# Attention loop of a one-core language-model tower written anew: scores in halves, products two and four batches behind, router steps over seven batches, part of the normalising on POOL

**Profiler page.** How to read it: one execution, slowest core, us unless ns; L and a number is a source line. 1 busy time by engine, 2 the same in 40 slices (tenths; PEclk the granted TensorE clock), 3 DMA queues, 4 the chain that set the end, 5 groups by cost and what they waited for, 6 DMA issues and landing times.

```text
span 409.7 us, 9352 instructions
## 1 busy us (share of the span) xinstructions
PE 275.7 (67%) x2466; PEld 227.5 (56%) x2467; DVE 245.2 (60%) x839; ACT 173.2 (42%) x489; POOL 223.2 (54%) x271
## 2 busy tenths in 40 slices
PE   1918788877788683131007999899998989888600
PEld 1515455555555461020006988898898979877500
DVE  4572263658948958365003877777786767665236
ACT  2155455584573460500012655565565545443100
POOL 6036010010478476777751777777777777777700
PEclk9975789999898776555555999999999999999555
DMA  3799940000010010111959555643333333220086
GB/s 77 226 349 353 348 149 2 2 2 2 28 55 28 28 55 26 46 54 33 191 141 275 132 127 134 141 120 87 89 84 83 89 91 87 64 56 14 2 296 217
DMA packets 57976, 44.87 MB, mean 110 GB/s; under 512 B 9100, under 2 KB 53736, under 8 KB 57944
## 3 DMA queue, kind: packets, MB, share of 16 engines
q1 hardware_dynamic: 45706, 31.76, 28.8%
q0 software_dynamic: 6144, 8.56, 6.9%
q10 hardware_dynamic: 6094, 4.15, 3.5%
HBM read 30.46 MB, written 18.16 MB: 119 GB/s over the span
## 4 chain that ended last, share of the span: by engine, by line
PE 34%; DVE 21%; issue 13%; SPq 9%; DMA 8%; POOL 7%; ACT 6%; POOLq 0%; DVEq 0%; ACTq 0%
PE scores L802 5%; PE routed L812 4%; DVE stage_area L1268 4%; POOL expert_outputs L521 4%; PE context L812 4%; POOL dispatched_rows L496 4%; SPq L348 3%; SPq L354 3%; PE scores L795 3%; DVE h L1540 3%; DMA expert_outputs<-stage_area 3%; DMA stage_area<-dispatched_rows 2%; PE turned L802 2%; PE projected L802 2%; PE scores L654 2%
## 5 line engine op out<-in xcount | busy, mean ns | idle before, releaser
L521 POOL DMA_INDIRECT expert_outputs<-stage_area x128 | 125.8, 983 | 50.5 <-issue 27.8
L496 POOL DMA_INDIRECT dispatched_rows<-experts,pick_row x64 | 62.8, 981 | 48.2 <-DVE experts L1414 29.9
L1110 ACT ACTIVATE stage_area<-scores,stage_area 128x128 f32<-128x128 f32 x128 | 47.0, 367 | 66.9 <-PE scores L802 65.7
L795 PE MATMUL scores<-ident,stage_area 128*128 128x128 f32 x128 | 37.4, 292 | 36.4 <-DMA stage_area<-dispatched_rows 29.0
L1495 DVE COPY stage_area<-scores 128x128 f32<-128x128 f32 x128 | 36.1, 282 | 35.2 <-PE scores L795 35.1
L1103 ACT COPY stage_area<-experts 128x258 f32 x128 | 50.8, 398 | 8.6 <-DVE stage_area L1499 7.5
L802 PE MATMUL scores<-stage_area 128*128 128x128 f32 x256 | 54.1, 294 | 0.1
L802 PEld LDWEIGHTS scores<-stage_area 128*128 128x128 f32 x256 | 41.1, 200 | 1.1 <-issue 0.2
L795 PEld LDWEIGHTS scores<-ident,stage_area 128*128 128x128 f32 x128 | 18.5, 144 | 41.9 <-issue 32.1
L812 PE MATMUL routed<-experts,stage_area 128*128 x256 | 39.8, 278 | 0.4 <-issue 0.2
L812 PE MATMUL context<-experts,stage_area 128*128 x256 | 39.6, 278 | 0.1
(11 more groups left out here) (233 smaller groups left out, 518.7 us busy)
## 6 DMA issues: line engine op xcount, KB each, us to landing
experts<-in_L_ffn_W_dram SPq DMA_DIRECT2D x12, 1024.0 KB, 11.8
stage_area<-dispatched_rows SPq DMA_DIRECT2D x128, 66.0 KB
experts<-expert_outputs SPq DMA_DIRECT2D x4, 1024.0 KB, 9.1
dispatched_rows<-pad_rows SPq DMA_DIRECT2D x57, 66.0 KB, 4.3
experts<-in_L_ffn_W_dram ACTq DMA_DIRECT2D x2, 1024.0 KB, 8.0
expert_outputs<-stage_area POOLq DMA_INDIRECT x128, 2.2
experts<-in_L_ffn_W_dram SPq DMA_DIRECT2D x2, 896.0 KB, 11.2
dispatched_rows<-experts,pick_row POOLq DMA_INDIRECT x64, 2.3
```

The source lines that it names most:

```text
L496: nc.gpsimd.indirect_dma_start(x_rows, bass.IndirectOffsetOnAxis(ap=pick_row[:, c % 2, q, j:j + 1], axis=0), payload[:, c % 2, q, j, :], N ...
L521: nc.gpsimd.indirect_dma_start(y_rows, bass.IndirectOffsetOnAxis(ap=x_t[:, r, D:D + 1].bitcast(U32), axis=0), y_t[:, r, :], None, bounds_c ...
L795: nc.tensor.transpose(x_bank[r % 2][:, 0:128], x_t[:, r, 0:D], ident[:]).then_inc(s("xT_t_ps"), 1)
L1110: nc.scalar.activation(hT_t[:, r % 2, 0, :], h_bank[0][r % 2][:, 0:128], ACT.Relu, bias=w_now[:, r % W_BUFS, FF:FF + 1]).then_inc(s("hT0"), 1)
```

**Starting point.**

| what | us |
|---|---|
| median of three runs (413.32 to 417.10) | 416.98 |
| the profiled execution's own time | 411.47 |
| its span | 409.7 |
| busy in the span: PE, DVE, ACT, POOL | 275.7, 245.2, 173.2, 223.2 |
| first row maximum of batch 0 starts | 37.55 |
| first transfer of the first group starts | 106.78 |
| last transfer of the last group starts | 207.77 |
| last scatter of expert outputs starts | 386.14 |

**Computes.**

```python
h = tok_ref(x, ...)                       # embeddings, positions, layer norm
h = h + attn_ref(layernorm(h), ...)       # attention, output projection, layer norm
h = h + ffn_ref(layernorm(h), ...)        # two-level routed experts

# attn_ref
scores = einsum('bhtd,bhsd->bhts', Q, K) / scale
ctx = einsum('bhts,bhsd->bhtd', softmax(scores, axis=-1), V)
y = einsum('btd,ed->bte', ctx, W_o) + x
return layernorm(y) * ln_gamma + ln_beta

# ffn_ref
v1, i1 = top_k(xt @ g1, 2);  w1 = softmax(v1)
v2, i2 = top_k(einsum('td,gde->tge', xt, g2), 2);  w2 = softmax(v2)
h = relu(einsum('td,gedh->tgeh', xt, W1) + b1)
y = einsum('tgeh,gehd->tged', h, W2) + b2
out = sum over the picked groups and experts of w1 * w2 * y
```

**Modification.** The attention loop is rewritten. Batch n's scores are taken in two halves, each waiting for its own half of the exponentials of batch n-1. The context of batch n-1, its turning back for n-2 and the output projection of n-4 are done in step n. Queries and keys come from one bank, the keys without a zero-padded weight, and two masked copies on ACT take the place of the padded projection. The router's steps of a group are spread over steps n to n+6 from `HIDDEN_AT`, where they took five steps in all. POOL normalises the inputs from batch 4 on and does `hidden` for groups 0 and 1 ahead of its first dispatch. The combine weights move from POOL to DVE, and they and the bias products go ahead of the tile loop. PE gets 17 matmuls of its own ("spin") before the loop. The reciprocal of the pair weights becomes a logarithm and an exponential on ACT.

```diff
-    LATEST = B + 6
+    LATEST = B + 11
+    MOMENTS_AT = (7, 11, 15, 19)
+    HIDDEN_AT = (8, 12, 16, 20)
+    BY_POOL = (0, 1)
+    OUT_AFTER = 4
...
+        def moments_due(n):
+            return [c for c in range(RC) if MOMENTS_AT[c] == n]
+        def due(n, after):
+            return [c for c in range(RC) if HIDDEN_AT[c] + after == n]
+        ROWS, FIRST, SECOND, RANKS, PLACES = 2, 3, 4, 5, 6
...
-            pool.wait_ge(s("attn_norm_in"), 32)
+            for b in range(CH, 2 * CH):
+                normed_in(b)
+            add_beta(0)
+            for b in range(2 * CH, 3 * CH):
+                normed_in(b)
+            add_beta(1)
+            hidden(0)
+            for b in range(3 * CH, B):
+                normed_in(b)
+            add_beta(2)
+            add_beta(3)
+            hidden(1)
             for c in range(RC):
-                if c == 0:
-                    for k in range(3):
-                        add_beta(k)
-                if c == 1:
-                    add_beta(3)
                 dispatch(c)
-                if c < RC - 1:
-                    combine_weights(c)
-            combine_weights(RC - 1)
...
+            pe.wait_ge(s("max_set"), 1)
+            spin(10)
+            pe.wait_ge(s("h0_aggr"), CH)
+            spin(7)
...
+            def queries_keys(q):
+                ge(pe, "y", 2 * q - OUT_AFTER)
+                pe.wait_ge(s("xaT"), q + 1)
+                nc.tensor.matmul(PB[:, 0:256], w_q[:], xaT[:, :], start=True, stop=True)
+                nc.tensor.matmul(PB[:, 256:512], w_k[:], xaT[:, :], start=True, stop=True).then_inc(s("qk_ps"), 1)
...
-            def scores_for_max(b):
-                pe.wait_ge(s("kT"), b // 2 + 1)
-                ge(pe, "probs", 2 * b)
-                for i in range(HQ):
+            def scores_for_max(b, half):
+                pe.wait_ge(s("qk_here"), 3 * (b // 2 + 1))
+                ge(pe, "probs", 2 * b - 1 + half)
+                for i in (2 * half, 2 * half + 1):
                     ins = nc.tensor.matmul(scores[:, i, 0:256], queries_of(b, i), keys_of(b, i), start=True, stop=True)
                 ins.then_inc(s("scores"), 1)
...
+            def batch(n):                       # PE
+                if 0 <= n - OUT_AFTER < B:
+                    out_proj(n - OUT_AFTER)
+                if n < B:
+                    scores_for_max(n, 0)
+                    scores_for_max(n, 1)
+                if 0 <= n - 2 < B:
+                    context_back(n - 2)
+                for c in due(n, RANKS):
+                    router_ranks(c)
+                for c in due(n, ROWS):
+                    router_rows(c)
+                if n < B and n % 2 == 0:
+                    values_turned(n // 2)
+                elif n < B - 1 and n % 2 == 1:
+                    queries_keys((n + 1) // 2)
+                if n < B:
+                    max_turned(n)
+                    scores_turned(n)
+                if 0 <= n - 1 < B:
+                    context(n - 1)
+                for c in due(n, ROWS):
+                    router_logits(c)
+                if 0 <= n - 2 < B:
+                    context_out(n - 2)
...
             def hidden_normed(c, lo, hi):
                 act.wait_ge(s("h1_moments"), c + 1)
                 if c > 1:
                     act.wait_ge(s(f"dispatched{c % 2}"), 16 * PICKS * sum(ROUTED[c % 2:c:2]))
-                for q in range(ROUTED[c]):
+                for q in range(lo, hi):
                     nc.scalar.activation(payload[:, c % 2, q, :, 0:D],
...
+            def batch(n):                       # ACT
+                if n < B:
+                    max_copy(n)
+                for c in due(n, ROWS):
+                    xfT_copy(c)
+                if n < B and n % 2 == 0:
+                    values_turned_copy(n // 2)
+                elif n < B - 1 and n % 2 == 1:
+                    queries_keys_copy((n + 1) // 2)
+                if n < B:
+                    exps(n, 0)
+                    exps(n, 1)
+                if 0 <= n - 1 < B:
+                    context_copy(n - 1)
+                if 0 <= n - 2 < B:
+                    cxT_copy(n - 2)
...
+                for c in due(n, RANKS):
+                    base_copy(c)
+                for c in due(n, 1):
+                    hidden_normed(c, 2, ROUTED[c])
+                for c in moments_due(n):
+                    first_guess(c, 0)
+                    if c not in BY_POOL:
+                        attention_normed(c)
+                for c in due(n, 0):
+                    first_guess(c, 1)
+                    hidden_normed(c, 0, 2)
+                for c in due(n, SECOND):
+                    gaps(c)
...
+            def batch(n):                       # DVE
+                if 0 <= n - OUT_AFTER < B:
+                    residual(n - OUT_AFTER)
+                if n < B:
+                    maxima(n, 0)
+                    maxima(n, 1)
+                if 0 <= n - 2 < B:
+                    normed_context(n - 2)
+                if 0 <= n - OUT_AFTER < B:
+                    residual_stats(n - OUT_AFTER)
+                for c in moments_due(n):
+                    attention_variances(c)
...
+                for c in due(n, RANKS):
+                    pair_weights(c)
+                    first_rows(c)
+                for c in due(n, PLACES):
+                    placing(c)
+                for c in due(n, FIRST):
+                    first_picks(c)
+                for c in due(n, SECOND):
+                    second_best(c)
+                    second_picks(c)
+                for c in due(n, 0):
+                    if c not in BY_POOL:
+                        hidden(c)
+                    hidden_moments(c)
...
+            for c in range(RC):                 # DVE, ahead of the tile loop
+                combine_weights(c)
+            for c in range(NCH):
+                biases(c)
```

More of the change, by code:

```diff
@@ L173, in tower_kernel @@
         cx = take([P, 2, D])
-        cxT = take([P, P])
+        cxT = take([P, 2, P])
         again()
@@ L461, in _, with normed_in @@
                                         ).then_inc(s("h0_here"), 1)
-            comb = Steps(pool, "combine_steps")
-            def add_beta(c):
-                pool.wait_ge(s("xa"), CH * (c + 1))
-                nc.gpsimd.tensor_tensor(some(h, c * CH, CH), some(h, c * CH, CH),
+            def normed_in(b):
+                pool.wait_ge(s("xa_moments"), 1 + [k for k, (lo, hi) in enumerate(IN_GROUPS) if lo <= b < hi][0])
+                ge(pool, "y", b - XA_RING + 1)
+                nc.gpsimd.tensor_scalar(xa[:, b % XA_RING, :], h[:, b, :], xa_rstd[:, b:b + 1], xa_shift[:, b:b + 1],
+                                        ALU.mult, ALU.add).then_inc(s("xa_later"), 1)
@@ L469, in add_beta @@
+            def add_beta(c):
+                pool.wait_ge(s("attn_norm_in"), 32)
+                if c == 0:
+                    pool.wait_ge(s("xa"), CH)
+                else:
+                    pool.wait_ge(s("xa_later"), CH * c)
+                nc.gpsimd.tensor_tensor(h[:, c * CH:(c + 1) * CH], h[:, c * CH:(c + 1) * CH],
                                         bet_a[:].unsqueeze(1).broadcast_to([P, CH, D]), ALU.add
                                         ).then_inc(s("beta_added"), 1)
[L472 to L489, removed]
@@ new lines, in hidden @@
+            def hidden(c):
+                n, rows = ROUTED[c], slice(FROM[c], FROM[c + 1])
+                pool.wait_ge(s("y_moments"), c + 1)
+                for q in range(n):
+                    nc.gpsimd.tensor_scalar(y[:, c % 2, q, :], y[:, c % 2, q, :], rstd_of[:, 0, q:q + 1],
+                                            shift[:, 0, q:q + 1], ALU.mult, ALU.add).then_inc(s("y_normed"), 1)
+                pool.wait_ge(s("y_normed"), FROM[c + 1])
+                nc.gpsimd.tensor_tensor(y[:, c % 2, 0:n, :], y[:, c % 2, 0:n, :],
+                                        gam_a[:].unsqueeze(1).broadcast_to([P, n, D]), ALU.mult).then_inc(s("y_scaled"), 1)
+                pool.wait_ge(s("y_scaled"), c + 1)
+                pool.wait_ge(s("beta_added"), c + 1)
+                nc.gpsimd.tensor_tensor(h[:, rows, :], h[:, rows, :], y[:, c % 2, 0:n, :], ALU.add
+                                        ).then_inc(s("h1_here"), 1)
@@ L528, in _ @@
         def _(pe):
[L530 to L543, removed]
             def positions(c):
@@ L565, in embedding, with spin @@
                 ins.then_inc(s("embedded"), CH)
+            def spin(n):
+                for i in range(n):
+                    nc.tensor.matmul(scores[:, 2, :], ones[:], ones[:].unsqueeze(1).broadcast_to([P, 4, P]), start=True,
+                                     stop=True)
+            pe.wait_ge(s("ident_ready"), 1)
             pe.wait_ge(s("pos_in"), 16)
@@ L572, in _ @@
             spread_codes(1)
+            pe.wait_ge(s("rcT_ready"), 2)
+            pe.wait_ge(s("w_T"), 1)
```

(141 more changed lines are left out.)

269 lines of the change are left out of this document (68 added, 201 removed).

**After the run.** Slower: a run takes 4.2% more time than it did.

The changed kernel takes 431.83 us (median of four runs, 431.71 to 432.08), against 416.6 us for the kernel before in the runs beside it: a ratio of 1.0425, 95% interval 1.0363 to 1.0486. It is slower. The profiled span grew from 409.7 to 430.3 us; the profiled run of before was one of its fastest (411.47 us), so the two spans lie 20.6 us apart and the two medians 15.2.

A forecast was written before the change was run, and what follows sets the result against it. The prediction took POOL's last transfer, ahead of the tile loop, to bound the kernel: 417 + 3 = 420 us. It predicted 419.5 us, 8 in 10 between 407 and 430, slower by over 1% 0.42.

The forecast's parts named there:

- The tile loop waits for the last transfer, and each group takes POOL about 20 us: POOL's sending before the tile loop: 16 transfers a group about 1.27 us apart; the change is worth what moves the last.
- A batch comes to 5.2 us, not under 4.8: Attention loop: halved scores and the narrower key product bring a plain batch from 5.70 to 5.2 us.
- From a start at 34 to 36 us, 14 x 5.2 + 4 gives the first transfer at 111 to 113 us: Attention loop to POOL's first transfer: first group placed in step 14; transfer at 111 to 113 us, against 106.78.
- the + 4: The 4 us added after 14 batches of 5.2 us to reach POOL's first transfer.
- POOL waits about 9 us twice, since the gap exponentials stand behind a write that waits for landing: POOL's sending: 2 us landing, 7 us writing, weights and placing each time; groups take 81 + 18 = 99 us.
- Combine weights and bias products lie in the shadow: 0: Combine weights and bias products, in the shadow of the sending before as after: worth 0.
- The strongest way to the other side: Attention loop and sending: first transfer at 103, last at 193, giving 402 us; faster by over 1% had 0.26.
- the 3 us forecast: Last transfer of the last group: starts at 210 to 212 us instead of 207.77, 3 us later.

**Why the prediction was wrong in size.**

**The main cause.** The rows of the last group are sent 20.2 us later (last transfer at 228.00 instead of 207.77 us), and that is the loss. Two things make it. The first transfer starts 24.55 us later, at 131.33 us instead of 106.78. And the sending, from first to last transfer, gave back only 4.3 us of that (96.7 us instead of 101.0), because on ACT the gap exponentials of a group stood behind a write that waits for transfers to land. With those exponentials moved ahead of it, and nothing else, the sending took 84.6 us, the last transfer started 13.35 us earlier (1.1 us of it at the first row maximum already) and the kernel took 418.4 us instead of 431.8. With the router's steps from the rows to the placing as close together as before, which also frees the exponentials, it took 418.6 us, and with `hidden` of the first two groups back on ACT and DVE besides 415.2 us, level with the kernel before (ratio 1.0002, 0.9949 to 1.0054). In that last kernel the first transfer still starts at 113.93 us, 7.2 us later than before; it has three of the five steps by which the placing moved, and no run took those back.

**The first transfer's 24.55 us, taken apart.** At the row maxima of batch 10 the new loop is 8.3 us ahead (98.77 against 107.09). Before, the first group was placed just ahead of that maximum, in step 9. Now it is placed in step 14, whose row maximum is four batches on, and those take 29.0 us (98.77 to 127.75). The placing comes 3.6 us after the maximum instead of 0.3 us ahead of it: 3.9 us more. -8.3 + 29.0 + 3.9 = 24.6.

**Point by point.**

- *The tile loop waits for the last transfer, and each group takes POOL about 20 us.* Held. The rest of the span after the last transfer is 202.3 us, before 201.9.
- *A batch comes to 5.2 us, not under 4.8.* Held for plain batches, which took 4.93 us. The reasons were read less well. PE's busy time before was 4.8 us a batch and not about 5.1, since 12 us hold 2.1 batches of 5.70; after, it is 4.4 us (17.55 us busy in the four plain steps). And DVE's wait of 2.60 to 4.00 us ahead of the row maxima did not go, it moved: 0.35 us there, and 2.37 us ahead of the sum of the output projection, so 2.7 us in a batch of 4.93.
- *From a start at 34 to 36 us, 14 x 5.2 + 4 gives the first transfer at 111 to 113 us.* This is the step that failed, by 19 us. The start was early (31.09) and the + 4 was right (3.6), but the 14 batches took 96.7 us, not 72.8: 6.9 us each. The rate of undisturbed batches was laid on steps that the trace of before already showed to be no such batches: there the first three took 21.8 us, 7.3 each (36.94 to 58.70), and four with router work 29.0 us, 7.3 each (78.06 to 107.09). The first three steps took 27.0 us instead of 15.6, 11.4 over. The seven steps with router work took 50.0 us instead of 36.4, 13.6 over. Only the four between ran as forecast (19.7 us). As an estimate after the fact from these rows, 35 + 3 x 7.3 + 4 x 5.2 + 7 x 7.3 + 4 gives a first transfer at 133 us, near the 131.33 measured.
- *POOL waits about 9 us twice, since the gap exponentials stand behind a write that waits for landing.* The mechanism held: 7.87 and 7.33 us, and moving the exponentials took the first to 0.40 and the second to 2.95. The four groups took 96.7 us from first to last transfer where 99 were forecast. The fault was to see this as a reason why little is gained, and to give it no price of its own beside the late start; it is worth about 12 us of the sending.
- *Combine weights and bias products lie in the shadow: 0.* Held, by the unchanged 202 us behind the last transfer.
- *The strongest way to the other side: 4.8 us a batch from 32 us on and halved waits give 402 us.* The start and the plain rate came about nearly so. It failed on the early batches, in which the granted clock was 0.58 in spite of the 17 matmuls ahead of the loop (before, without them, 0.69 in its first three steps), on the steps with router work, and on the waits, which were not halved. (The 7.3 us a batch that this way gave for before counted from the second half of the first maximum, at 37.55; from its first half, at 36.94, it is 7.4.)

The sign of the 3 us forecast was right, and 15 us were measured. In the traces the last transfer moved 20.2 us instead of 3, and the first transfer, 19 us later than forecast, accounts for all of the difference; the sending was 2 us shorter than forecast.

**What the early steps waited for** is seen in the trace after, but was not tried by a run. Timeline of the whole core after, between 48 and 53 us:

```profile
48.18 1.26 POOL L461 TENSOR_TENSOR h<-h,xfT 128x512 f32<-128x512 f32 x1 [7.39 <-ACT h L913]
...
49.52 1.26 POOL L464 TENSOR_TENSOR h<-h,xfT 128x512 f32<-128x512 f32 x1
...
50.76 1.73 POOL L471 TENSOR_SCALAR stage_area<-h,xa_rstd,xa_shift 128x128 f32<-128x128 f32 x4
...
51.78 0.66 PE L617 MATMUL projected<-ident,stage_area 128*128 128x128 f32 x2 [3.59 <-POOL stage_area L471]
...
52.69 0.27 ACT L941 COPY stage_area<-turned 128x128 f32<-128x128 f32 x1 [4.66 <-PE turned L663]
```

POOL scales another group of embeddings (L461, L464) before it normalises the inputs of batches 4 to 7 (L471). PE turns those inputs (L617) ahead of batch 2's own row maxima (L663) in its program, so batch 2 stands still behind batch 4's inputs. The granted clock was 0.58 from 31 to 58 us, so mostly at the 1.2 GHz level, with PE busy 19.2 of 27 us. An estimate from these rows: PE was busy 6.4 us a step and idle 2.6, where the four plain steps had 4.4 and 0.5, so the excess is about half longer work and half waiting. What lowered the clock, and what a run without the wait would take, stays open.

**What the steps with router work waited for** is in part known. With `hidden` on ACT and DVE the two steps that follow it took 6.2 and 4.9 us (row maxima at 83.98, 90.15 and 95.08) instead of 7.3 and 7.5, the next one 6.6 instead of 5.9, and the first transfer came 3.1 us earlier. On POOL that work is a longer chain: two of its operations over 128x512 take 1.27 us each, where DVE took 0.69. The Trainium skill (Trainium Architecture — The Big Picture, The five engines, in one table) has GpSimd at streaming elementwise work 2 times slower than DVE; this trace agrees, 1.27 against 0.69 us, a factor of 1.8.

**What to carry to other kernels.**

Find the serial resource that ends last (here POOL's 64 transfers, some 81 us of work) and ask of every change when that resource gets its first item and whether it idles between items; a faster loop in front of it is worth nothing if the first item leaves in a later step of that loop. When stages are moved against each other in a program of in-order engines, look in every step for a short instruction that someone waits for, standing behind one that waits for a transfer; swapping the two was worth about 12 us here. And a rate read from undisturbed steps may be laid only on undisturbed steps: time the first steps and those with side work from their own rows.

**What the runs showed of the hardware that was not expected.**

Some short operations of DVE ended only when the POOL operation beside them ended. In the timelines of POOL and DVE after:

```profile
39.52 1.27 POOL L464 TENSOR_TENSOR h<-h,xfT 128x512 f32<-128x512 f32 x1
```

```profile
39.50 0.16 DVE L1202 SCALAR_TENSOR_TENSOR xa_rstd<-xa_rstd,guess_in 128x4 f32<-128x4 f32 x1
39.70 1.11 DVE L1203 SCALAR_TENSOR_TENSOR xa_rstd<-xa_rstd,guess_in 128x4 f32<-128x4 f32 x1
40.84 0.16 DVE L1204 SCALAR_TENSOR_TENSOR xa_shift<-spread_in,xa_rstd 128x4 f32<-128x4 f32 x1
```

An operation on four columns takes 0.16 us, and 1.11 us when it starts inside POOL's; it ends at 40.81, POOL's at 40.79. The Trainium skill (Trainium Architecture — The Big Picture, What this means for kernel authors) says that on the engine side only the port pair shared by DVE and GpSimd contends, and that it is an exclusive lock and not a split of bandwidth. This row agrees. It is not so for every DVE operation: the row maxima, which read the scores from PSUM, kept 0.68 to 0.69 us each through the whole loop, also at 83.97 us, beside a POOL operation over 128x128 that started at 83.95. Where such a pair meets, work moved from DVE to POOL is not fully taken off DVE; in these rows it was about a microsecond at a time.

A second point: beside the issue of a transfer its landing counts, where an engine waits for it. Group 0's last transfer starts at 151.37 us, and ACT's write goes on at 153.78; the chain of waits has 2.31 us between them as the transfer itself (the profile's page gives a median of 2.3 us from issue to landing). The Trainium skill (DMA: Bandwidth & Descriptors, Anatomy of one DMA — SWDGE (gpsimd) path) gives, as a fit, 2.0 us plus bytes over 436e3 for one transfer; for the 128 rows of 132 words, 67.6 KB, an estimate by that page is 2.16 us, and this trace's 2.31 us is close to it.
